# Routed experts in a hybrid kernel: from dense over all tokens to rows scattered by expert

**Trace summary.** The page is one execution under the profiler, slowest core; times in us unless marked ns, Lnnn a source line. Parts: engine busy times, 40 slices in busy tenths (PEclk is TensorE's granted clock), DMA queues, the critical chain, the costliest instruction groups (busy, mean ns, idle before and its releaser), DMA issues. The chain is left out here.

```text
span 2169.5 us, 22245 instructions
## 1 busy us (share of the span) xinstructions
PE 1716.5 (79%) x7218; PEld 1022.5 (47%) x7218; DVE 1810.1 (83%) x2391; ACT 1148.7 (53%) x1741; POOL 682.2 (31%) x445
## 2 busy tenths in 40 slices
PE   5465378847978987689876988679877888899988
PEld 2121134522535544455453655355444555576666
DVE  2799999999989899898899989998998999834341
ACT  2533336633645555555654546455555554566655
POOL 0001302720344323433334323443234433233233
PEclk9585568957978998889987999889998998999999
DMA  2254354444333432343342433234323443400000
GB/s 80 49 116 97 79 106 85 100 87 92 66 66 79 86 69 59 69 88 73 73 88 45 94 77 64 63 68 88 69 59 73 90 82 74 89 12 11 1 11 10
DMA packets 46820, 151.01 MB, mean 70 GB/s; under 512 B 3133, under 2 KB 29808, under 8 KB 30320
## 3 DMA queue, kind: packets, MB, share of 16 engines
q0 software_dynamic: 18432, 134.23, 30.7%
q1 hardware_dynamic: 28272, 15.34, 2.5%
HBM read 11.14 MB, written 4.19 MB: 7 GB/s over the span
## 5 line engine op out<-in xcount | busy, mean ns | idle before, releaser
L826 DVE TENSOR_TENSOR_SCAN hs<-dA,hs 128x1024 f32<-128x1024 f32 x256 | 650.3, 2581 | 5.8
L1170 PE MATMUL ffn_bank<-fnT,w1s 128*128 128x512 f32 x1024 | 543.0, 657 | 73.3 <-ACT hid L581 69.2
L1182 PE MATMUL ffn_bank<-w2s,hid 128*128 128x128 f32 x4096 | 545.4, 291 | 0.0
L1182 PEld LDWEIGHTS ffn_bank<-w2s,hid 128*128 128x128 f32 x4096 | 507.4, 203 | 56.3 <-issue 56.3
L446 POOL TENSOR_TENSOR xr<-xr,wout_tmp 128x512 f32<-128x512 f32 x240 | 361.8, 1507 | 498.8 <-DVE wout_tmp L903 284.4
L1134 PE MATMUL bc_bank<-bcs,sel 64*128 64x512 f32 x512 | 283.9, 563 | 283.8 <-DVE hs L837 245.8
L581 ACT ACTIVATE hid<-ffn_bank 128x512 f32<-128x512 f32 x512 | 299.4, 597 | 224.8 <-PE ffn_bank L1170 222.9
L418 POOL DMA_DIRECT2D ypost<-hs x128 | 112.0, 875 | 874.7 <-DVE hs L837 850.8
L1134 PEld LDWEIGHTS bc_bank<-bcs,sel 64*128 64x128 f32 x512 | 105.6, 210 | 543.2 <-DVE hs L837 292.9
L1170 PEld LDWEIGHTS ffn_bank<-fnT,w1s 128*128 128x128 f32 x1024 | 185.5, 201 | 288.6 <-issue 184.1
L816 DVE TENSOR_TENSOR hs<-du,bc_bank 128x1024 f32<-128x1024 f32 x256 | 300.7, 1214 | 12.0 <-PE bc_bank L1134 8.8
(11 more groups left out here) (150 smaller groups left out, 1391.8 us busy)
## 6 DMA issues: line engine op xcount, KB each, us to landing
ypost<-hs POOLq DMA_DIRECT2D x128, 1024.0 KB, 7.0
xt<-in_x SPq DMA_DIRECT2D x8, 512.0 KB, 4.1
xh<-in_x SPq DMA_DIRECT2D x8, 512.0 KB, 4.9
out<-xr SPq DMA_DIRECT2D x8, 512.0 KB, 3.2
w1s<-in_w SPq DMA_DIRECT2D x1, 1024.0 KB, 6.1
dA<-in_in_w SPq DMA_DIRECT2D x1, 256.0 KB
dA<-in_out_w SPq DMA_DIRECT2D x1, 128.0 KB
dA<-in_Wqkv SPq DMA_DIRECT2D x1, 64.0 KB
```

The costliest lines, as they stand in the source:

```text
L826: last = nc.vector.tensor_tensor_scan(h[:, dh, :], dA[(n + q) % 3][:, dh, :], h[:, dh, :], 0.0, ALU.mult, ALU.add)
L1170: nc.tensor.matmul(ffn_bank[u % 3][:, :], w1s[:, e, fc * P:(fc + 1) * P], fnT[f][:, th * BANK:(th + 1) * BANK], start=True, stop=True).the ...
L1182: last = nc.tensor.matmul(ffn_bank[u % 3][:, tb * C:(tb + 1) * C], hid[:, v, fc, tb * P:(tb + 1) * P], w2s[:, e, fc, :], start=(fc == 0), ...
```

**Starting point.**

- time, median of 3: 2173.49 us (2172.06 to 2177.2)
- profiled execution: 2171.26 us, span 2169.5 us, mean granted clock 0.869
- busy PE / DVE / ACT / POOL: 79% / 83% / 53% / 31%
- queue of GpSimd's DMAs: 134.23 MB, 30.7% of the 16 DMA engines' span
- queue of SyncE's DMAs: 28272 packets, 15.34 MB, 2.5%

**Reference program.**

```python
x = x + state_space(_layernorm(x))        # 256 channels x 16 states, a scan over the 1024 tokens
x = x + ffn(_layernorm(x))
x = x + attention(_layernorm(x))
x = x + ffn(_layernorm(x))

def ffn(x):
    logits = tokens @ router_w.T
    topk_vals, topk_idx = jax.lax.top_k(logits, 2)
    weights = jax.nn.softmax(topk_vals, axis=-1)
    h = jax.nn.gelu(jnp.einsum('td,edf->etf', tokens, w1), approximate=False)
    out_all = jnp.einsum('etf,efd->etd', h, w2)
    # weighted sum of the two chosen experts' rows
```

**Change tried.** Each FFN pass now ranks the tokens by expert (one-hot counts, a scan and small matmuls), and gives each of its 2 x 1024 token rows a lane in 23 tiles of 128 lanes, where each tile belongs to one expert. GpSimd scatters the rows to DRAM with 16 indirect DMAs of 128 rows; SyncE loads tiles and the first weights of each tile's expert by groups of 4 tiles; TensorE turns the rows and multiplies; the results go to DRAM, and 16 indirect DMAs gather them back; GpSimd weights and adds them. The six groups of a pass stand in three slots (B1 to B3 or A1 to A3). TensorE takes each tile's expert from a register. The loop over steps is unrolled. VectorE's and ScalarE's weighting of expert outputs is gone.

```diff
@@ buffers
-        w1s = sb("w1s", [P, NE, FF])
-        w2s = sb("w2s", [P, NE, FC, C])
+        w2s = sb("w2s", [P, FC, NE * C])
...
+    lane_rows = [nc.dram_tensor(f"lane_rows{i}", (SLOTS_MAX, C), F32, kind="Internal").ap() for i in range(2)]
+    lane_outs = [nc.dram_tensor(f"lane_outs{i}", (TILES * P, C), F32, kind="Internal").ap() for i in range(2)]
...
+    TOP = 2
+    TILES = TOP * TB + NE - 1
+    GT = 4
+    GROUPS = -(-TILES // GT)
...
+        xres = [sb(f"xres{i}", [P, TB, C]) for i in range(3)]
+        fn = [sb(f"fn{i}", [P, TB, C]) for i in range(2)]
+        fnT = sb("fnT", [P, T])
+        xg = [sb(f"xg{i}", [P, GT, C]) for i in range(2)]
+        w1g = [sb(f"w1g{i}", [P, GT, FF]) for i in range(2)]
@@ steps
-            for i in range(3):
-                step(i % 2, i)
-
-            with eng.Fori(0, (NB - 4) // 2) as t:
-                for k in range(2):
-                    step((3 + k) % 2, t * 2 + (3 + k))
-            for i in range(NB - 1, NB + 3):
+            for i in range(NB + 3):
                 step(i % 2, i)
@@ SP: groups loaded and stored
+            def load_group(b, f, g, first_row):
+                r, n = ffn_set(b, f)
+                if g == 0 and ffn_pass(b, f) == 0:
+                    sp.wait_ge(cleared, 32)
+                if g == 0:
+                    sp.wait_ge(dispatched[r], 16 * TOP * TB * (n + 1))
+                if g >= 2:
+                    sp.wait_ge(ffn_full[bank_of(g - 2, HID_HI)], bank_full(b, f, g - 2, HID_HI))
+                for j in range(tiles_in(g)):
+                    sp.dma_start(w1g[g % 2][:, j, :], w1_rows[bass.ds(first_row[g * GT + j], C), :]).then_inc(group_in[g % 2], 16)
+                n_t = tiles_in(g)
+                sp.dma_start(xg[g % 2][:, 0:n_t, :], lane_rows[r][g * GT * P:(g * GT + n_t) * P, :]
+                             .rearrange("(j p) c -> p j c", p=P)).then_inc(group_in[g % 2], 16)
+            def store_group(b, f, g):
+                r, n = ffn_set(b, f)
+                if g == 0 and n > 0:
+                    for k in range(2):
+                        sp.wait_ge(picked_in[r][k], 64 * (QUARTERS // 2) * n)
+                sp.wait_ge(ffn_free[bank_of(g, OUT)], bank_kept(b, f, g, OUT))
+                n_t = tiles_in(g)
+                sp.dma_start(lane_outs[r][g * GT * P:(g * GT + n_t) * P, :].rearrange("(j p) c -> p j c", p=P),
+                             yg[g % 2][:, 0:n_t, :]).then_inc(group_out[g % 2], 16)
@@ POOL
-            def add_expert(i, q, f, g, v):
...
+            def dispatch(b, f, part):
+                r, n = ffn_set(b, f)
+                src = normed(b + 2, LN_FFN2) if f else normed(b + 1, LN_FFN1)
+                if part == 0:
+                    pool.wait_ge(placed, route_done(b, f))
+                    if n == 0:
+                        pool.wait_ge(cleared, 32)
+                    if n > 0:
+                        for g in (GROUPS - 2, GROUPS - 1):
+                            pool.wait_ge(group_in[g % 2], group_landed(b - 1 if n == b else b, f if n == b else 0, g))
+                for j in range(part * TOP * TB // 2, (part + 1) * TOP * TB // 2):
+                    k, tb = j % TOP, j // TOP
+                    nc.gpsimd.indirect_dma_start(lane_rows[r], bass.IndirectOffsetOnAxis(ap=lane[r][:, k, tb:tb + 1], axis=0),
+                                                 src[:, tb, :], None).then_inc(dispatched[r], 16)
+            def pick(b, f, quarter):
+                r, n = ffn_set(b, f)
+                to = picked[quarter % 2]
+                if quarter == 0:
+                    for k in range(2):
+                        pool.wait_ge(group_out[k], group_stored(b, f, GROUPS - 2 + k))
+                if quarter >= 2 or ffn_pass(b, f) > 0:
+                    pool.wait_ge(combined, ffn_pass(b, f) * QUARTERS + quarter - 1)
+                for k in range(TOP):
+                    for j in range(2):
+                        tb = quarter * 2 + j
+                        nc.gpsimd.indirect_dma_start(to[:, k, j, :], None, lane_outs[r],
+                                                     bass.IndirectOffsetOnAxis(ap=lane[r][:, k, tb:tb + 1], axis=0)
+                                                     ).then_inc(picked_in[r][quarter % 2], 16)
+            def combine(b, f, quarter):
+                r, n = ffn_set(b, f)
+                to, xb = picked[quarter % 2], xres[b % 3]
+                tbs = slice(quarter * 2, quarter * 2 + 2)
+                use = 2 * (ffn_pass(b, f) * QUARTERS + quarter)
+                if quarter == 0:
+                    pool.wait_ge(routed, route_done(b, f))
+                pool.wait_ge(picked_in[r][quarter % 2], 64 * (n * (QUARTERS // 2) + quarter // 2 + 1))
+                nc.gpsimd.tensor_tensor(to[:, :, :, :], to[:, :, :, :],
+                                        gate[r][:, :, tbs].unsqueeze(3).to_broadcast([P, TOP, 2, C]), ALU.mult).then_inc(pick_step, 1)
+                pool.wait_ge(pick_step, use + 1)
+                nc.gpsimd.tensor_tensor(to[:, 0, :, :], to[:, 0, :, :], to[:, 1, :, :], ALU.add).then_inc(pick_step, 1)
+                pool.wait_ge(pick_step, use + 2)
+                nc.gpsimd.tensor_tensor(xb[:, tbs, :], xb[:, tbs, :], to[:, 0, :, :], ALU.add).then_inc(combined, 1)
+            def store(b):
+                pool.wait_ge(combined, (ffn_pass(b, 1) + 1) * QUARTERS)
+                nc.gpsimd.dma_start(out[b].rearrange("(b p) c -> p b c", p=P), xres[b % 3][:, :, :]).then_inc(stored, 16)
 
@@ POOL step (where the new calls stand)
+                def state(n):
+                    if has(i, 0):
+                        sum_states(i, q, n)
                 for s, slot in enumerate(SLOTS):
                     mslot = attention_slot(i, s)
...
+                    if slot == "B0" and h:
                         gate_y(i, 1 - q)
...
+                    if slot == "B0" and has(i, 3) and i <= NB + 1:
+                        dispatch(i - 3, 1, 1)
+                    if slot == "B0" and last and m:
+                        pick(i - 2, 0, 0)
+                        pick(i - 2, 0, 1)
+                        combine(i - 2, 0, 0)
+                        pick(i - 2, 0, 2)
+                        combine(i - 2, 0, 1)
+                        pick(i - 2, 0, 3)
+                        combine(i - 2, 0, 2)
+                        combine(i - 2, 0, 3)
+                    if slot == "A0" and h:
+                        dispatch(i - 1, 0, 1)
+                    if mslot == "A0" and m:
+                        add_bias(i)
+                    if last and mslot == "A3" and m:
+                        dispatch(i - 2, 1, 0)
+                        dispatch(i - 2, 1, 1)
+                    one = m and not last and slot in ("B1", "B2")
+                    two = has(i, 3) and slot in ("A0", "A1")
+                    b, f = (i - 2, 0) if one else (i - 3, 1)
+                    first, second = (one or two) and slot in ("B1", "A0"), (one or two) and slot in ("B2", "A1")
+                    if first:
+                        pick(b, f, 0)
+                        pick(b, f, 1)
+                    if second:
+                        combine(b, f, 1)
+                        pick(b, f, 3)
+                    state(2 * s)
+                    if first:
+                        combine(b, f, 0)
+                        pick(b, f, 2)
+                    if second:
+                        combine(b, f, 2)
+                    if slot == "B3" and h:
+                        dispatch(i - 1, 0, 0)
+                    if not last and mslot == "A3" and m:
+                        dispatch(i - 2, 1, 0)
+                    state(2 * s + 1)
+                    if second:
+                        combine(b, f, 3)
+                    if slot == "A1" and has(i, 3):
+                        store(i - 3)
@@ ACT
-            def weigh_expert(i, f, g, v):
...
-            def gelu(i, f, g, u):
...
+            def keep_rows(b, f, g):
+                n = tiles_in(g) * P
+                act.wait_ge(ffn_full[bank_of(g, TURN)], bank_full(b, f, g, TURN))
+                nc.scalar.activation(xgT[:, 0:n], ffn_bank[bank_of(g, TURN)][:, 0:n], ACT.Copy).then_inc(ffn_free[bank_of(g, TURN)], 1)
+            def gelu(b, f, g, hi):
+                what = HID_HI if hi else HID_LO
+                n = min(2, tiles_in(g) - 2 * hi)
+                act.wait_ge(ffn_full[bank_of(g, what)], bank_full(b, f, g, what))
+                nc.scalar.activation(hid[:, 2 * hi:2 * hi + n, :, :],
+                                     ffn_bank[bank_of(g, what)][:, 0:n * FF].rearrange("p (j c s) -> p j c s", c=FC, s=P),
+                                     ACT.Gelu).then_inc(ffn_free[bank_of(g, what)], 1)
+            def keep_out(b, f, g):
+                n = tiles_in(g)
+                if g >= 2 or ffn_pass(b, f) > 0:
+                    act.wait_ge(group_out[g % 2], group_stored(b, f, g) - 16)
+                act.wait_ge(ffn_full[bank_of(g, OUT)], bank_full(b, f, g, OUT))
```

(146 more changed lines are left out.)

337 lines of the change are left out of this document (170 added, 167 removed).

**Outcome.** Run time went up by 6.9%.

The changed kernel takes 2321.14 us (median of 4 executions, 2316.87 to 2334.81) where the kernel before takes 2174.13 us: a ratio of 1.0686, 95% interval 1.0638 to 1.0733. It is 147 us slower; 2103 us were forecast, with a range to 2240.

What follows compares the result with a forecast made beforehand. VectorE was taken to bound the kernel while states run, TensorE the dense groups after 1890 us. 2173 - 75 (VectorE relief) + 25 (20 stalls, 5 register loads) - 20 (tail) gave about 2103 us, range 2030 to 2240.

Steps and rivals of the forecast that it cites:

- VectorE bounds the loop and is relieved of some 75 us.: Loop: VectorE, busy 404 of 440 us, loses weighting and gains ranking, net 11 us a step, about 75 us in all.
- 64 indirect DMAs a step at 0.87 us each come in blocks of up to 8, or 7 us, and cost 20 us of stalls over the kernel.: Loop, GpSimd: issues take 56 us a step; late issue or shared DMA engines can stall VectorE, 20 us allowed.
- Register loads for the experts on TensorE cost 5 us.: TensorE: loading experts' registers was allowed 5 us over the kernel.
- The drain after the last state gains 20 us.: Tail: three overlapping pass spans, each 45 us groups and 40 us moving rows, with attention about 260 us, gaining 20 us.
- The forecast's strongest way to the other side: Loop and tail: indirect DMAs near 2 us, blocks of 16 us, stalls 15 us a step, about 2260 us; slower overall 0.27.
- traffic of weights on the DMA engines: Follow-up rival, DMA engines: weight and row traffic causes the loss, so direct moves stay above 2260 us; no chance given.
- the program's length: Follow-up rival, instruction fetch: the longer program costs time, so the unrolled dense kernel exceeds 2200 us; no chance given.
- TensorE's granted clock: Follow-up rival, TensorE: lower clock and its order of work cause the loss; direct moves stay above 2260 us; no chance given.

**Why the prediction was wrong.**

The main cause is the indirect DMAs: GpSimd spent about 755 us on 512 of them. With the same bytes moved by 128 direct DMAs (rows not ordered by expert) the kernel took 2179.6 us in place of 2321.1, so the indirect moves account for 142 us, nearly the 147 by which the kernel is slower. That it is their time on GpSimd was tested with small memsets put in GpSimd's way for 476 us, and no indirect DMA: the kernel then took 2276.6 us, so 97 of the 142 us came back. By the profiled executions that shows it for the last three steps (56 of 63 us back) and in part for the loop (37 of 90 us back).

The steps from the kernel before are, each by one run: the loop unrolled, -18.5 us (2155.5); the experts sparse, with direct moves and fixed addresses, +4.6 (2160.1, within the intervals of the two ratios, some 4 us each, so no clear difference); registers for the experts on TensorE, +19.5 (2179.6); indirect in place of direct moves, +141.5 (2321.1).

The forecast, 2103 us, put the last accumulation at about 1845 us and the drain after it at 260 us. The profiled execution has 1949 and 385 us: some 100 us of the miss lie in the loop and 125 us in the drain.

- *"VectorE bounds the loop and is relieved of some 75 us."* The relief was real: from 130 us to the last accumulation its busy time fell from 1643 to 1535 us. But VectorE's idle time there rose from 122 to 283 us, and ate it up. Even with direct moves and fixed addresses the last accumulation came only 31 us before that of the unrolled dense kernel (1849 against 1880 us).

- *"64 indirect DMAs a step at 0.87 us each come in blocks of up to 8, or 7 us, and cost 20 us of stalls over the kernel."* This is the step that failed in the loop, by its size: VectorE waited 116 us in 12 places for late accumulations. The price was taken from the issue of a direct DMA. An indirect issue took 0.94 us at least, 1.23 and 1.12 us in the mean for scatter and gather, up to 2.86 us, and 0.3 us passed between two. The blocks were not read in GpSimd's order either: at slot A0 (the fifth of a step's eight slots) a half scatter, the bias and a half gather follow each other, 27 us ahead of an accumulation, when two states take some 28 (220 us for 16). Issuing the accumulation ahead of the gathers made it worse (2355.1 us), as the same burst then stood ahead of the next accumulation. GpSimd as a whole wasn't full, at 48% of the span, so the length of the burst looks decisive; an order with the moves in small pieces between the states, which would show it, was not tried.

- *The long issues.* They stand beside VectorE's scans. 88 of the 512 issues took over 1.5 us (2.14 us in the mean), and 83 of these overlap a scan; of the 420 under 1.1 us only 31 do. The gather that took 2.80 us began at 1084.4 us, within two scans from 1082.8 to 1088.6, and in the drain, without scans, the means are 0.97 us. The 88 cost some 103 us more than short ones would, by an estimate from these means. The Trainium skill, "SBUF — State Buffer", in its section "SBUF: two separate sides", says that GpSimd writes its DMA descriptors through ports that VectorE can lock, and names VectorE operations in a two-port mode as what holds them, or with two SBUF inputs where the GpSimd operation reads SBUF. The trace agrees in that the scan reads dA and hs from SBUF; no run here took the scans away, so that the lock is the cause of the long issues is not shown.

- *"Register loads for the experts on TensorE cost 5 us."* They cost 19.5 us: with direct moves the kernel took 2179.6 us with them, and 2160.1 us with fixed addresses in their place. TensorE loads 23 registers at the head of a pass, ahead of a spread of B or C that VectorE needs.

- *"The drain after the last state gains 20 us."* This is the other step that failed, and it had the direction wrong: the drain lost 111 us in the profiled execution, 274 us became 385. TensorE's work in it did shrink, from 256 to 168 us, but the drain had been filled by TensorE's throughput, and became a chain of dependent moves. The forecast named that chain and gave a pass 45 us for the groups and 40 us for moving rows. The last pass took 110 us: 37 for the groups, so that term held, and 73 for moving the rows, their landings and the sums, with 32 issues at 1.27 us from one to the next. Direct moves took 63 us off the drain (to 322 us), and the memsets brought 56 of them back. The rest, some 45 us against the 273 us of the dense unrolled kernel, stays with direct moves and fixed addresses (316 us).

- *Unrolling* was given no price, and is worth 18.5 us (the dense kernel went from 2174.0 to 2155.5 us). The Trainium skill, "Runtime: NRT & Kernel Launch", section "Instruction fetch mechanics", says that a taken branch can force a fetch that the engine waits for, and gives this as a reason to unroll. The time agrees in its direction, but the trace doesn't show such waits: VectorE's scans took 12.1 us less in the unrolled kernel, which is most of the gain. The cause stays open.

- *The forecast's strongest way to the other side*, 2260 us, was slow indirect issues in blocks longer than a state, late accumulations and a longer drain. That is the mechanism that came. Its price wasn't: it asked for near 2 us an issue, and the issues took 1.17 us in the mean and 0.3 us between two; the blocks became long because scatter, bias and gather stood together.

Rivals that fell are traffic of weights on the DMA engines (without the reloads of first weights, 47 MB less, the kernel was 15 us faster), and the program's length (unrolled, the dense kernel is faster). TensorE's granted clock, 0.869 before and near 0.70 in all sparse variants, can't explain the 142 us, as it was 0.711 at 2179.6 us and 0.703 at 2276.6 us. Its part in the 45 us of the drain, and in the 76 us that VectorE still waits for spreads with direct moves and fixed addresses, stays open, beside TensorE's waits in order for ScalarE's copies of turned rows (134 us in the loop with direct moves and fixed addresses) and for loaded rows (49 us).

**What to carry to other kernels.**

Before work is taken from one engine by gather and scatter, add up the issues on the engine that makes them, with their own price and gap, and write down its order of instructions around whatever else it must issue on time: the longest burst between two such instructions can count more than the load, and here it was 27 us on an engine that was busy for 48% of the span. Less arithmetic on an engine that then waits for another is no gain, and where a stage is bound by throughput, splitting it into dependent moves through DRAM can make it longer though every engine does less. A change that also alters the loop form is to be held against the old work in the new form.

**What the runs showed of the hardware.**

- An indirect DMA of 128 rows of 512 bytes (64 KB) occupied GpSimd for 0.94 us at least and 0.96 to 0.97 us in the median, about as long as a direct DMA of 1 MB (0.83 at least, 0.90 in the median) or of 256 KB (0.75 at least, 0.79 to 1.07 in the median). So the number of issues set the cost here, not the bytes. Between two indirect issues stood 0.3 us.
- GpSimd's sums of 128x256 elements (L602 and L604) took 0.72 to 1.13 us away from VectorE's scans, nearly all of them 0.72 to 0.75, and 1.6 to 2.7 us in all 30 cases that overlapped one. VectorE's scans in turn depended on what GpSimd did: with direct moves they took 2389 ns in the mean, and with only the memsets added 2485 ns.
- Unrolling the four looped steps of 11 saved 18.5 us, 0.8%.
